# Routed experts for chosen token-expert pairs only, in 47 gathered slots of 128 rows

### What does this kernel compute?

```python
x2 = rmsnorm(hid, ln2_w).reshape(-1, h)                 # 1024 x 256
probs = jax.nn.softmax(x2 @ gate_w.T, axis=-1)          # 16 experts
top_w, top_i = jax.lax.top_k(probs, 4)
top_w = top_w / jnp.sum(top_w, axis=-1, keepdims=True)
wfull = jnp.sum(jax.nn.one_hot(top_i, 16) * top_w[..., None], axis=1)
gu = jnp.einsum('th,eih->tei', x2, w1)                  # per expert 2 x 176 channels
act = jax.nn.silu(gu[..., :176]) * gu[..., 176:]
down = jnp.einsum('tei,ehi->teh', act, w2)
routed = jnp.einsum('te,teh->th', wfull, down)
shared = silu(x2 @ sh_gu_w.T [:352]) * (... [352:]) @ sh_down_w.T
return hid + routed + shared
```

### Which lines change?

The shared expert keeps its dense form, as three chunks (`wsh`, `wsl`) loaded and split during the last pair of heads. Its down product now writes rows of tokens (four tiles of 3 matmuls with 256 columns for a chunk and half). The routed experts are computed for chosen pairs only. 1,024 x 4 pairs sorted by expert, each expert rounded up to whole slots of 128 rows, take at most 47 slots, and the kernel always runs 47. An unused row reads token 1023 and writes to a spare row.

- Routing: DVE makes a mask of the chosen experts; PE counts places with triangular and all-ones matmuls (`pe_prefix`); DVE turns them into a row and a slot of each pair (`dve_places`, `dve_rows`), PE into a list of tokens by slot (`pe_list`, 32 fp32 matmuls of 47 columns); `dve_tokens` and `dve_slot_experts` give the addresses and the expert of each slot.
- Weights: all 16 experts' gate and up weights lie in SBUF, split (`G`, 16 x 2 x 704 columns); the down weights (`wd`) lie there unsplit in float32. They take the place of tensors of earlier stages.
- A slot: POOL fetches 128 rows of `x2d` (HBM) by an indirect DMA; PE transposes them (2), ACT and DVE split them, PE reads the expert number into a register and multiplies (6 fp32r matmuls of 352 columns), ACT silu, DVE multiply, PE transposes (2), DVE copies, PE multiplies down (2 float32 matmuls of 256 columns), ACT copies, POOL stores 128 rows to `yb` (HBM) by an indirect DMA. PE's order interleaves four slots.
- The end: four 1 MB loads bring each token's 4 rows back; DVE adds them with their weights (32 operations of 128x256), SP stores.

```diff
-        def channels(eng, work):          # 25 chunks, dense, and all that hangs on them
...
+SLOTS = (N * TOPK + E3 * (P - 1)) // P                       # 47
+GROUPS = (range(0, 3), range(3, 7), range(7, 11), range(11, 16))
+TAIL_E = {3: 11, 5: 12, 7: 13, 9: 14, 11: 15}
+POOL_E = 6
+        def sp_shared(sp):
+            sp.wait_ge(s_x1, B)
+            sp.wait_ge(s_oe1, 2 * B)
+            for c in range(SC):
+                sp.dma_start(wslf[:, c, :, :].rearrange("p s n -> p (s n)"), sh_in[c]).then_inc(s_sh, 16)
...
+            for b in range(4):
+                sp.wait_ge(s_sc[b], 16 * ((SLOTS - 1 - b) // 4 + 1))
+            view = yb[0:TOPK * N, :].rearrange("(g t p k) d -> g p t (k d)", g=4, p=P, k=TOPK)
+            for g in range(4):
+                sp.dma_start(YK[g], view[g]).then_inc(s_yk[g], 16)
+        def pool_gather(pool, s):
+            if s >= 4:
+                pool.wait_ge(n4.tr, TURNED + s - 3)
+            pool.indirect_dma_start(xg[:, s % 4, :], None, x2d[:, :], bass.IndirectOffsetOnAxis(ap=tok[:, s:s + 1], axis=0))\
+                .then_inc(s_ga[s % 4], 16)
+        def pool_scatter(pool, s):
+            pool.wait_ge(s_oe3, 2 * H3 + s + 1)
+            pool.indirect_dma_start(yb[:, :], bass.IndirectOffsetOnAxis(ap=dst[:, s:s + 1], axis=0), ysb[:, s % 4, :], None)\
+                .then_inc(s_sc[s % 4], 16)
+        def pool_moe(pool):
+            for e in range(3):
+                expert_low(pool, e, s_glp)
+            for g in range(2):
+                rms_gpsimd(pool, n4, g)
+            pool.wait_ge(s_acc, 4 * PAIRS)
+            pool.tensor_tensor(x[:, :, :], x[:, :, :], acc[:, :, :], ALU.add).then_inc(s_xh, 1)
+            for e in range(3, POOL_E):
+                expert_low(pool, e, s_glp)
+            for k in range(TOPK):
+                pool_onehot(pool, k)
+            pool.wait_ge(s_xd, DONE + 32)
+            pool.wait_ge(s_rt, RT_TOK)
+            for s in range(6):
+                pool_gather(pool, s)
+            for s in range(SLOTS + 3):
+                if s + 6 < SLOTS:
+                    pool_gather(pool, s + 6)
+                if s >= 3:
+                    pool_scatter(pool, s - 3)
+        def act_slot_silu(act, s):
+            act.wait_ge(s_gu3, SHARES + s + 1)
+            if s >= 2:
+                act.wait_ge(s_am, SHARES + s - 1)
+            act.activation(sg[:, s % 2, :], GS_PS[s % 2][:, 0:INNER], ACT.Silu).then_inc(s_gs, 1)
+        def pe_slot_gate_up(pe, s):
+            pe.wait_ge(n4.hl, TURNED + s + 1)
+            if s >= 2:
+                pe.wait_ge(s_am, SHARES + s - 1)
...
+            e = pe.value_load(esl[0:1, s:s + 1], min_val=0, max_val=E3 - 1)
+            for q in range(KC):
+                cols = slice(q * GW, (q + 1) * GW)
+                rhs = [G[:, bass.ds(e, 1), i, cols].rearrange("p a n -> p (a n)") for i in range(2)]
+                mm = matmul3(pe, GS_PS[s % 2][:, 0:GW], (xTh[:, s % 2, q, :], xTl[:, s % 2, q, :]), rhs, q == 0, q == KC - 1)
+            mm.then_inc(s_gu3, 1)
+        def pe_moe(pe):
+            pe.wait_ge(s_gate, 16)
+            for g in range(2):
+                transposes(pe, n4, h, g)
+            for g in range(2):
+                pe_logits(pe, g)
...
+            for s in range(SLOTS + 2):
+                if s + 2 < SLOTS:
+                    pe_turn(pe, s + 2)
+                if s < SLOTS:
+                    experts[s] = pe_slot_gate_up(pe, s)
+                if 0 < s <= SLOTS:
+                    pe_slot_turn(pe, s - 1)
+                if s >= 2:
+                    pe_slot_down(pe, s - 2, experts[s - 2])
+        def dve_rows(dve, k):
...
+            dve.tensor_tensor(Vk[k], cst[:, C_SLOT:C_SLOT + SLOTS].unsqueeze(1).to_broadcast([P, NT, SLOTS]),
+                              pb[:, :, k:k + 1].to_broadcast([P, NT, SLOTS]), ALU.is_equal).then_inc(s_rt, 1)
+            dve.tensor_tensor(Rk[k], cst[:, C_ROW:C_ROW + P].unsqueeze(1).to_broadcast([P, NT, P]),
+                              row[:, :, k:k + 1].to_broadcast([P, NT, P]), ALU.is_equal).then_inc(s_rt, 1)
+        def dve_moe(dve):
...
+            for s in range(SLOTS + 1):
+                if s >= 1:
+                    dve_slot_turned(dve, s - 1)
+                if s < SLOTS:
+                    dve_slot_act(dve, s)
+                if s + 2 < SLOTS:
+                    dve_turned(dve, s + 2)
+                if s - 1 in TAIL_E:
+                    expert_low(dve, TAIL_E[s - 1], s_gld)
```

More of the change, by code:

```diff
@@ L1238, in slot @@
                     act_wo3(act, p, first)
+                if last and 4 <= u < 4 + SC:
+                    act_shared_high(act, u - 4)
             return slot
@@ L1268, in slot @@
                     pool_wo3(pool, p)
+                if last and 4 <= u < 4 + SC:
+                    pool_shared_low(pool, u - 4)
             return slot
@@ L1294, in decoder_kernel @@
-        by_group = nc.dram_tensor("by_group", [NCH * P // GROUP, N], F32, kind="Internal").ap()
-        G_PS, U_PS, Y_PS = bank[0:2], bank[2:4], bank[4:8]
-        s_gate = sem("s_gate")
-        s_gz = sem("s_gz")
+        for s in (late, prep):
+            s.close()
+        with nc.sbuf_tensor("Gf", [P, E3, 2, KC * GW], F32) as Gf:
+            pass
+        G = sb("G", [P, E3, 2, KC * GW], F32R)
+        kept = HEAD - (E3 * 2 * KC * GW * 4 - PREP)
+        assert kept >= 0
+        sb("head_rest", [P, kept // 4 + KEPT // 4])
@@ L1315, in decoder_kernel @@
         s_dn = sem("s_dn")
[L1316 to L1319, removed]
+        s_yx = sem("s_yx")
         s_xh = sem("s_xh")
[L1321 to L1324, removed]
-        def channels(eng, work):
[L1328 to L1331, removed]
@@ L1336, in sp_channels @@
[L1336 to L1377, removed]
@@ L1379, in act_split @@
[L1379 to L1394, removed]
@@ new lines, in pe_list, with pe_turn @@
+        def pe_list(pe, k):
+            pe.wait_ge(s_rt, RT_POS + 2 * k + 2)
+            pe.wait_ge(s_V, k + 1)
+            for t in range(NT):
+                mm = pe.matmul(LS_PS[:, 0:SLOTS], Rk[k][:, t, :], Vk[k][:, t, :], start=(k == 0 and t == 0),
+                               stop=(k == TOPK - 1 and t == NT - 1), skip_group_check=True)
+            mm.then_inc(s_pf, 1)
+        def pe_turn(pe, s):
+            pe.wait_ge(s_ga[s % 4], 16 * (s // 4 + 1))
+            if s >= 2:
+                pe.wait_ge(n4.hl, TURNED + s - 1)
+            else:
+                pe.wait_ge(s_am, 2 * SC - 1 + s)
+            for q in range(KC):
+                mm = pe.transpose(XT_PS[s % 2][:, q * P:(q + 1) * P], xg[:, s % 4, q * P:(q + 1) * P], ident[:, :])
+            mm.then_inc(n4.tr, 1)
@@ L1544, in wide, with dve_shared_out @@
+        def dve_shared_out(dve, hf):
+            dve.wait_ge(s_xh, 1)
+            dve.wait_ge(s_dn, SC * (hf + 1))
+            for i in range(2):
+                xs = x[:, GT * hf + 2 * i:GT * hf + 2 * i + 2, :].rearrange("p t d -> p (t d)")
+                dve.tensor_tensor(xs, xs, Y_PS[i][:, :], ALU.add).then_inc(s_yx, 1)
         def wide(a, tiles=NT):
@@ L1666, in _ @@
             pool_stats1(pool, 1)
[L1667 to L1669 removed]
+            pool.memset(gate[:, :, :], 0.0).then_inc(s_init, 1)
             pool_stats1(pool, 2)
@@ L1688, in _ @@
             run3(pool, pool_slot3(pool))
-            pool_split(pool, 0, 0)
-            for g in range(2):
-                rms_gpsimd(pool, n4, g)
-            pool.memset(wb[0:SHARED - ALONE * P, ALONE % WSLOTS, :], 1.0).then_inc(s_one, 1)
-            pool.tensor_tensor(x[:, :, :], x[:, :, :], acc[:, :, :], ALU.add).then_inc(s_xh, 1)
-            pool_channels(pool)
+            pool_moe(pool)
         @block.scalar
```

717 lines of the change are left out of this document (469 added, 248 removed).

### What does the profiler show before the change?

How to read it: one execution, slowest core, us unless ns; L and a number is a source line. 1 busy time by engine, 2 the same in 40 slices (tenths; PEclk the granted TensorE clock), 3 DMA queues, 4 the chain that set the end, 5 groups by cost and what they waited for, 6 DMA issues and landing times.

```text
span 729.8 us, 13180 instructions
## 1 busy us (share of the span) xinstructions
PE 671.7 (92%) x4127; PEld 575.3 (79%) x4136; DVE 467.2 (64%) x1008; ACT 372.8 (51%) x1090; POOL 273.1 (37%) x327
## 2 busy tenths in 40 slices
PE   7589878899789999999999999966989999999997
PEld 4477766698679999999999999955768888888885
DVE  5886887478756666666666666636646666556564
ACT  2277888243456565656565656535433343443333
POOL 6767886003534433333333333233312222223220
PEclk9899999799999999999999999979999999999999
DMA  4699920000000101010010101000054544454531
GB/s 139 153 185 209 153 47 15 1 1 2 1 0 2 58 14 46 18 40 32 25 41 17 53 4 58 2 22 1 25 171 108 114 111 103 101 114 116 110 91 58
DMA packets 25088, 46.68 MB, mean 64 GB/s; under 512 B 2918, under 2 KB 13542, under 8 KB 25055
## 3 DMA queue, kind: packets, MB, share of 16 engines
q1 hardware_dynamic: 23999, 45.61, 26.0%
q10 hardware_dynamic: 1056, 0.66, 0.5%
HBM read 40.95 MB, written 6.13 MB: 65 GB/s over the span
## 4 chain that ended last, share of the span: by engine, by line
PE 68%; DVE 12%; issue 9%; ACT 5%; POOL 4%; another core or an unknown queue 0%; ACTq 0%; DVEq 0%; POOLq 0%
PE bank L211 57%; PE bank L1105 2%; POOL p L609 1%; PE bank L1188 1%; PE bank L1096 1%; PE bank L490 1%; DVE ctxTl L1215 1%; DVE nmax L591 1%; PE bank L414 1%; DVE h L386 1%; DVE pt L625 1%; POOL wml L1393 1%; ACT p L599 1%; DVE k3l L1075 1%; PE bank L506 1%
## 5 line engine op out<-in xcount | busy, mean ns | idle before, releaser
L264 POOL TENSOR_TENSOR p_sb<-p_sb,prec 128x256 f32<-128x256 f32 (+1 forms) x128 | 62.3, 508 | 148.8 <-DVE prec L258 148.8
L1393 POOL TENSOR_TENSOR wml<-wm,wmh 128x512 fp32r<-128x512 f32 (+1 forms) x50 | 55.3, 1107 | 162.4 <-ACT wmh L1388 162.3
L211 PE MATMUL bank<-hTh,wmh 128*128 128x512 f32 x200 | 80.5, 402 | 4.5 <-POOL wml L1393 2.7
L211 PE MATMUL bank<-hTh,wml 128*128 128x512 f32 x200 | 80.4, 402 | 0.0
L211 PE MATMUL bank<-hTl,wmh 128*128 128x512 f32 x200 | 79.7, 399 | 0.0
L251 ACT ACTIVATE p_sb<-bank,nmax 128x256 f32<-128x256 f32 x64 | 30.4, 475 | 90.2 <-DVE nmax L244 90.2
L1412 ACT ACTIVATE amh<-am 128x512 fp32r<-128x512 f32 x50 | 31.6, 631 | 86.1 <-DVE am L1512 78.6
L599 ACT ACTIVATE p<-bank,nmax 128x256 f32<-128x256 f32 (+1 forms) x128 | 52.6, 426 | 22.4 <-DVE nmax L591 22.1
L1492 DVE TENSOR_TENSOR aml<-am,amh 128x512 fp32r<-128x512 f32 x50 | 35.9, 719 | 39.2 <-ACT amh L1412 39.2
L609 POOL TENSOR_TENSOR p<-p,rec 128x512 f32<-128x512 f32 x48 | 50.2, 1054 | 23.5 <-DVE rec L604 23.2
L1508 DVE TENSOR_TENSOR gs<-gs,bank 128x512 f32<-128x512 f32 x46 | 31.6, 687 | 41.5 <-ACT gs L1406 41.4
(11 more groups left out here) (208 smaller groups left out, 2092.7 us busy)
## 6 DMA issues: line engine op xcount, KB each, us to landing
wb<-by_group SPq DMA_DIRECT2D x21, 512.0 KB
wm<-in SPq DMA_DIRECT2D x25, 384.0 KB, 6.2
qk<-staged SPq DMA_DIRECT2D x36, 128.0 KB, 6.0
staged<-qk SPq DMA_DIRECT2D x8, 512.0 KB, 6.2
w<-in SPq DMA_DIRECT2D x16, 256.0 KB, 3.3
wv<-in SPq DMA_DIRECT2D x9, 256.0 KB, 3.5
wo<-in SPq DMA_DIRECT2D x9, 256.0 KB, 2.7
qk<-staged SPq DMA_DIRECT2D x18, 64.0 KB, 2.3
```

What stands on the lines that cost most here:

```text
L211: mm = pe.matmul(out, lhs[a], rhs[b], start=(start and i == 0), stop=(stop and i == 2), skip_group_check=check)
L264: pool.tensor_tensor(p, p, r.to_broadcast(p.shape), ALU.mult).then_inc(u.pn, 1)
L1393: pool.tensor_tensor(wml[:, r, cols, :], wm[:, r, cols, :], wmh[:, r, cols, :].bitcast(F32), ALU.subtract).then_inc(s_wl, 1)
```

### How fast was the old version?

| what | value |
|---|---|
| median of 3 runs | 733.29 us (733.15 to 733.61) |
| profiled execution: its time, its span | 731.6 us, 729.8 us |
| PE busy | 671.7 us (92%) |
| DVE, ACT, POOL busy | 467.2, 372.8, 273.1 us |
| mean granted TensorE clock | 0.974 |

### What was predicted before the run?

PE's stream of 512-column matmuls was taken to bound the mixture stage. 554 us to the first slot, 47 slots of 2.6 and 28 for the end gave a 704 us span, plus 3.5: 708 us; 8 in 10: 686 to 771.

### What happened to the run time?

New time over old: 0.9577, so faster.

The changed kernel takes 701.78 us, median of 4 runs (699.36 to 703.92), against 733.22 us (730.77 to 733.61, 4 runs) for the kernel before beside it: ratio 0.9577 [0.9539, 0.9615]. It is 4.2% faster; the forecast was 708. The profiled execution, the fastest of the four, took 699.36 us with a span of 697.5 us.

What follows compares the result with a forecast made beforehand.

Steps and rivals of the forecast that it cites:

- The first slot: Stretch before the slots: the first gate and up product of a slot comes at 554 us (546 to 566).
- The list: DVE's operations in program order, from the first logits to the first slot's product, set the pace: 49.5 us.
- A slot: Pattern repeated 47 times, paced by its slowest engine, POOL and PE nearly equal: T = 2.6 us.
- PE's bound: PE's matmuls and transposes in one slot take together 2.3 us.
- POOL's term: POOL issues two indirect DMAs per slot at 1.25 us each, 2.5 us, with waits 2.6.
- The bounds: One indirect DMA issue on POOL: from 0.34 us (SP's plain issue) to 2.0 (twice POOL's power on 4 columns).
- 47 x T: All 47 slots at the same time T of 2.6 us; every 0.1 us of T is worth 4.7 us.
- The end: From the last gate and up product through the last store, the 4 MB read and DVE's additions: 28 us.
- POOL's software bound: Rival in the slots: an indirect DMA takes over 1.55 us of POOL; at 2.0 each 778 us; chance 0.28.
- The register load: Rival in the slots: PE's stream waits for the register; mild 727 us, chance 0.11; severe 764 us, chance 0.08.
- The lock: Rival in the slots: DVE's work shuts POOL's issue out, T = 3.8 us, time 764 us; chance 0.05.
- The transfers: In each slot, 128 KB in and 128 KB out take 0.7 us; buffers cover a landing of 2.2 us.

Runs made afterwards that it cites:

- half-row kernel: Changed kernel with each gather from slot 4 on fetching only the first 64 of its 128 rows; 700.18 us.
- first two experiments: Each against the changed kernel: expert number fixed in the code instead of read into a register, 702.6 us; SP's plain stores instead of POOL's scatters, 691.06 us.
- the pair of added operations: Changed kernel with one more DVE operation a slot: with two SBUF operands 705.67 us, with one operand in PSUM 703.59 us.
- the late addition: Changed kernel with POOL adding acc to x only after DVE's norm operations have written h; 696.98 us, ratio 0.9509.
- the late weights: Changed kernel with DVE computing the routing weights behind the last slot instead of before the slots; 703.11 us, ratio 0.9589.

### Why was the prediction right?

**The first slot** was forecast at 554, found at 555.10 in one profile and at 559.55 in the second, so the nearness of the first is partly luck. The list was right as a sum, 49.0 us from the first logits to the first slot's product against 49.5, with small errors both ways (places 4.5 instead of 4.0, weights 3.2 instead of 4.1). The start of it was 2 us late: DVE begins the logits at 506.13, not at 504, because between the norm's end (501.5, as said) and the logits lie not 2.2 us but 4.6, copies and the rounding rest of hT included. The reason given, that DVE sets the pace and PE has little to do, was only half right. Of these 49.0 us DVE was busy 39.1 and PE 41.1, where the prediction counted 25 for the shared expert, and about half of the chain of what ended last lies on PE's matmuls. The list of pairs on PE (8 us there) was no term of the sum; in the first profile it ends just as DVE's list asks for it, in the second DVE waits 3.12 us for it. The late weights show the same from the other side.

**A slot.** PE's bound of 2.3 measured 2.27. POOL's term came out right as a sum and wrong in its parts: I had put 1.25 us an issue and 0.1 a slot for waits; measured are 0.98 and 0.30 us behind each, 1.285, so 2.57 a pair against my 2.6. The 1.25 had no row of its kind behind it and was picked between 0.34 and 2.0: that it came so near is luck. The bounds (0.34 and 2.0) held. That the value lay nearer the power on 4 columns (1.02) than SP's plain issue was the deciding choice. The half-row kernel shows that the issue is nearly all fixed price; that the power is so too, which would make the likeness more than chance, no run tests.

**The step that was mis-sized is 47 x T.** I multiplied the steady time by all 47 slots: 122. Measured from the first product (555.10) to the last one's last matmul (it starts at 670.25) are 115.2, 2.45 a slot. The prediction had the four buffers in view, as cover for a landing, and not as four issues paid in advance; POOL has no scatter in the first three slots either. So the first third ran at PE's 2.27. The further kernels narrow that reading down: twelve input buffers lengthened the stretch at 2.27 by two slots only, since each scatter still stood behind a gather; with the gathers spread it went on for 33 distances. What was paid in advance counts only if the slower engine's order lets it.

**The end** took 27.2 us against 28: the landing of the first MB is at 682.3, 7.4 after the start of the last scatter's issue, and 32 additions take 12.8 where I had 14.7. The sum is 555.1 + 115.2 + 27.2 = 697.5, 6.5 below the 704 forecast: the slots took 7.0 less, the end 0.8 less, the start 1.1 more.

**The rivals.** POOL's software bound (over 1.55 us) did not come: 1.285. The register load was hidden in the slots (first two experiments) and cost 0.8 us once before them. The lock had 0.4 to 0.7 us an event on few events, not 1.2 us a slot; its "against", that DVE's three slot operations have a PSUM operand, fits the pair of added operations. The transfers were hidden: a gather lands 3.1 us after its issue, a scatter after 2.4, against the 2.2 of the earlier trace rows.

### What carries over to other kernels?

Price an indirect transfer by the instruction, some 1.3 us of POOL with what follows it (64 rows save 0.06 of it): fill all partitions, and give the store to another queue where the address allows it. Where two engines are nearly equal, look at the lead that the buffers allow and at the order in which the slower one serves its two customers: eight more buffers and a spread of the gathers brought the distances from 113.4 to 108.5 and 110.3, and then to 107.0, with the same instructions. Before work goes to an idle POOL, look at what DVE does beside it with two SBUF operands: the same kind of stall cost 4.2 us at the norm, and came back with 4.5 us when the weight parts were moved.

### What did the runs show of the hardware that was not expected?

- An indirect transfer of 128 rows of 1 KB takes POOL 0.97 (gather) and 0.99 us (scatter), plus 0.30 us; 64 rows take 0.91.
- The list of pairs on PE (32 small float32 matmuls of 47 columns, two records each, L1620) can decide when the tokens are known. Its second half, 32 records, first in the first profile of the changed kernel, then in the second:

```profile
530.33 4.58 PE L1620 MATMUL bank<-acc,h 128*128 128x47 f32 x32
```
```profile
533.25 6.11 PE L1620 MATMUL bank<-acc,h 128*128 128x47 f32 x32
```

In the second DVE waits for it, the tokens come at 539.9 instead of 535.4, and the execution was 4.5 us longer:

```profile
539.40 0.21 DVE L1822 TENSOR_TENSOR dst<-bank,cst 128x47 int32<-128x47 f32 x1 [3.12 <-PE bank L1620]
```

Of the 4.5 us 3 stand here, half of them by the longer list and half because PE came to it later; the rest was there before. In the eight profiles read for this the granted clock falls below 0.7, to 0.50 (1.2 GHz throughout) in four of them, in a window of 6 us between 530 and 542, after a stretch in which PE was busy without a break. Where it falls early in the list's second half, that half takes 6.1 to 6.5 us (the second profile of the changed kernel, the late addition, the late weights), where it falls near its end or behind it 4.35 to 4.65 (the other five). The two profiles suggest that this makes a good part of the spread of 699 to 704 us between executions; no run separates how much. Why the clock falls there stays open.
